# A loop on TensorE for five of the eight batches of the encoder's norm and projection

## The chip, the cores and the metric

The kernel runs on one core of one Trainium2 chip. The metric is the device time of one execution in microseconds, the median of three runs. A core has five engines with an instruction stream each: TensorE (PE, with its weight loads shown apart as PEld), VectorE (DVE), ScalarE (ACT), GpSimd (POOL) and SyncE (SP). They run side by side and wait for each other by semaphores. The instruction streams themselves lie in the memory of the chip and are brought to the engines by transfers of their own, which the profile shows as DMA queue q8, "instruction".

## The reference

A small transformer encodes 8 sequences of 1444 positions of 128 values and decodes 8 sequences of 100. A sparse attention follows that replaces ten rows of each result.

```python
# encoder: B, T, D, H = 8, 1444, 128, 16 heads of 8; float32
eb = _rel_bias(enc_rel, Ts, Ts)          # [H, T, T], by distance, cut at 127
xn = _ln(x, enc_n1_s, enc_n1_b)          # mean, variance, scale, shift
q, k, v = heads of  xn @ w.T + b
attn = softmax(q @ k.T / sqrt(8) + eb)
x = x + (attn @ v) @ w_out.T + b_out
x = x + relu(_ln(x) @ ff1.T + b1) @ ff2.T + b2
# decoder on 100 positions: causal self attention, cross attention to x, feed-forward
# then: the ten best rows of each sequence attend to the original 100 and replace themselves
```

## The kernel before

The program is a list of six phases that run one behind the other; between two of them all engines meet. Each phase gives every engine its own hand-written stream, and a scheduler takes no part: an engine runs its instructions in the order in which the code issues them, and waits where the code says so.

**Norm and projection of the encoder** (`norm_and_project_phase`, L85). The 1444 positions of one batch lie along the free axis in three chunks (484, 484, 476; `NC` is 3), the 128 features on the partitions. TensorE does three things. `norm(b)` (L196) sums over the partitions by a matmul with a constant matrix: three matmuls into `mean_ps` (L200), which wait for the chunk's load (`x_in`) and for the bank to be free (`centred`), and three into `var_ps` (L206). `spread_deviation(b)` (L209) spreads the reciprocal deviations over the partitions into `r_ps` (L213). `project(b)` (L215) makes, for each chunk, q (L220), k (L222) and four v tiles (L226). VectorE subtracts the mean (`xc`, L339), takes the reciprocals and the q, k and v out of PSUM; ScalarE takes the square root and writes the normalized chunk `xn` (L299); GpSimd loads `x`, squares, and splits off the remainders of q and k. On TensorE all eight batches are written out one after the other (L234). GpSimd (L274) and ScalarE (L318) run their part of this phase as loops already.

All matmuls here are float32. The program as built turns each such matmul call into four instructions, two weight loads and two matmuls, and a wait that doesn't fit onto a matmul into one more.

**Attention of the encoder** (`attention_phase`, L478). The work is cut into 128 units, one for each batch and head. TensorE's share of a unit walks over 12 tiles of 121 rows: `first_pass` (L730) makes plain scores into `a_ps` for VectorE, which takes the row maxima (L679); `exponents` (L745, L748) makes the scores again, with the maximum taken off and the near part of the bias added, into `b_ps` for ScalarE, which takes the exponentials (L819, `probs`); `multiply` (L759) multiplies these with the values into `o_ps`. The units are chained: a unit's second half is issued between the first pass of the next. Two units lead in, written out; then TensorE runs 31 rounds of a loop of four units each (L797 to L799); then the last units are written out (L800 on).

Every loop in the program is made by `hinted_loop`:

```python
def hinted_loop(nc, eng, start, end):
    return nc.Fori(start, end, engines=[eng.engine], hint_back_edge=True)
```

It puts a hint with the place of the loop's branch at the loop's head and a compare-and-branch at its end. In the program as built an instruction takes 64 bytes, and one round of the attention loop is 4263 instructions on TensorE, from the head to the branch.

Of the kernel before, what the change touches and what calls it, by code (L numbers as in the profile page):

```python
# [4 lines left out]
B, T, Q, D, H, HD = 8, 1444, 100, 128, 16, 8  # L5
# [47 lines left out]
def hinted_loop(nc, eng, start, end):  # L53

    return nc.Fori(start, end, engines=[eng.engine], hint_back_edge=True)
# [10 lines left out]
def done(n):  # L66

    return n + 1 + NC


def slot_free(n):

    return n + 1


def bank_free(n):

    return n + NC


BAND_AT = {1: (0,), 2: (1, 2)}
STEPS_AT = {3: (0, 1, 2, 3), 4: (4, 5, 6, 7), 5: (8, 9, 10, 11), 6: (12, 13, 14, 15)}


def norm_and_project_phase(nc, m):  # L85
# [5 lines left out]
    with ctx:  # L91
# [37 lines left out]
        def _(sp):  # L129
# [23 lines left out]
            def store_band(s):  # L153

                sp.wait_ge(s_band, s + 1)
                for i in range(4):
                    dst = m.d_band[:, SUB * s:SUB * s + SUB, i, :].rearrange("h r w -> r h w")
                    sp.dma_start(dst, piece[s][SUB * i:SUB * i + SUB, :, :]).then_inc(s_out, 16)
# [7 lines left out]
            for b in range(B):  # L166
# [9 lines left out]
                sp.dma_start(m.d_v[b].rearrange("h p x -> p h x"), v[:, :, :, :].rearrange("p h t d -> p h (t d)")).then_inc(v_st, 16)  # L176
                for s in BAND_AT.get(b, ()):
                    store_band(s)
# [11 lines left out]
        @block.tensor  # L190
        def _(pe):
            for s in (mean, var, q_mm, k_mm, v_mm, spread):
                pe.sem_inc(s, NC)

            def norm(b):
                for c in range(NC):  # L196
                    n, w = b * NC + c, CW[c]
                    pe.wait_ge(x_in[c], 16 * b + 16)
                    pe.wait_ge(centred, bank_free(n))
                    nc.tensor.matmul(mean_ps[:, 0:w], m.mean_w[:, :], x[:, c, 0:w], start=True, stop=True).then_inc(mean, 1)  # L200
                for c in range(NC):
                    n, w = b * NC + c, CW[c]
                    pe.wait_ge(squared, done(n))
                    if c == 0:
                        pe.wait_ge(dev, b + 1)
                    nc.tensor.matmul(var_ps[SUB * c:SUB * c + SUB, 0:CH], m.mean_w[:, 0:SUB], sq[:, c, 0:CH], start=True, stop=True).then_inc(var, 1)  # L206

            def spread_deviation(b):
                pe.wait_ge(recip, b + 2)  # L209
                for c in range(NC):  # L210
                    n, w = b * NC + c, CW[c]
                    pe.wait_ge(scaled, slot_free(n))
                    nc.tensor.matmul(r_ps[:, c, 0:w], pick[SUB * c:SUB * c + SUB, :], sd[SUB * c:SUB * c + SUB, 0:w], start=True, stop=True).then_inc(spread, 1)  # L213

            def project(b):  # L215
                for c in range(NC):
                    n, w = b * NC + c, CW[c]
                    pe.wait_ge(normed, done(n))
                    pe.wait_ge(q_out, bank_free(n))
                    nc.tensor.matmul(q_ps[:, 0:w], m.weight("e_q"), xn[:, c, 0:w], start=True, stop=True).then_inc(q_mm, 1)  # L220
                    pe.wait_ge(k_out, bank_free(n))
                    nc.tensor.matmul(k_ps[:, 0:w], m.weight("e_k"), xn[:, c, 0:w], start=True, stop=True).then_inc(k_mm, 1)  # L222
                    pe.wait_ge(v_out, bank_free(n))
                    for t in range(4):
                        rows = min(KT, w - KT * t)
                        last = nc.tensor.matmul(v_ps[0:rows, D * t:D * t + D], xn[:, c, KT * t:KT * t + rows], m.weight("e_v"), start=True, stop=True)  # L226
                    last.then_inc(v_mm, 1)

            pe.wait_ge(s_first, 16 * (3 + len(ROWV)))
            pe.wait_ge(picked, 2 + NC)  # L230
            norm(0)
            spread_deviation(0)
            pe.wait_ge(s_weights, 16)
            for b in range(B - 1):  # L234
                norm(b + 1)
                project(b)
                spread_deviation(b + 1)
            project(B - 1)
# [1985 lines left out]
```

## Time and profile before

| | us |
|---|---|
| median of three runs | 4749.02 (4748.15 to 4760.29) |
| the profiled execution's own time | 4751.24 |
| its span (first to last instruction) | 4749.6 |
| norm and projection of the encoder | 0 to 258.97 |
| lead-in of the encoder's attention | 258.97 to 350.14 |
| the 31 rounds of TensorE's attention loop | 350.14 to 3462.50 |
| the rest: last units, second half of the encoder, decoder, sparse attention | 3462.50 to 4749.6 |

The profile gives busy time by engine and by stage, the idle time in front of a group of instructions with the event that ended it (the releaser), a list of waits by line, and a timeline. A releaser called "issue" is idle time of an engine in which it waited for no event that the profile shows. Instructions that wait, branch or work on registers are not counted as busy, and the profile shows no row for them. The granted clock of TensorE is 1.00 through the attention loop and 0.78 in the first phase.

### The profile page before, as it was taken

The page shows a single profiled execution, that of the slowest core. Times are in us where ns is not written, and L with a number is a line of the kernel's source. Part 1 is how long each engine was busy: PE and PEld are TensorE (multiplying, and loading weights), DVE is VectorE, ACT ScalarE, POOL GpSimd, SP SyncE. Part 2 cuts the span into 40 slices and gives each one's busy share as a digit, 9 for nine tenths or more (in the row PEclk, how much of TensorE's full clock was granted, in tenths as well). Part 3 has the DMA queues.
Part 4 walks back from the last instruction along what each step waited for, and adds up shares of the span by engine and source line. Part 5 has one row for each costly group of instructions (what it writes and reads, how often), then busy time and mean ns, then how long its engine had stood idle before and what let it go on. Part 6 is the DMA issues. An engine that isn't in the chain of part 4 may idle for free. (4 is left out here: it accounts for less than half of the span.)

```text
span 4749.6 us, 186179 instructions
## 1 busy us (share of the span) xinstructions
PE 4313.1 (91%) x70882; PEld 2343.0 (49%) x70882; DVE 3543.7 (75%) x7486; ACT 3013.6 (63%) x5440; POOL 1347.6 (28%) x2290
## 2 busy tenths in 40 slices
PE   5659999999999999999999999999988886799968
PEld 1225555555555555555555555555544434534436
DVE  6658888888898888888888888888852224677522
ACT  2327777777777777777777777777763331134422
POOL 5643232332323323233332323323212123200000
PEclk7769999999999999999999999999999996689978
DMA  5531111111121111112111121111113323101012
GB/s 140 157 87 47 45 44 44 42 48 41 42 51 39 45 44 45 48 37 49 43 47 41 41 51 38 45 45 45 32 58 123 101 82 78 40 25 30 21 42 66
DMA packets 204278, 259.66 MB, mean 55 GB/s; under 512 B 121036, under 2 KB 162428, under 8 KB 203379
## 3 DMA queue, kind: packets, MB, share of 16 engines
q0 software_dynamic: 91136, 145.97, 12.0%
q1 hardware_dynamic: 112370, 102.51, 8.0%
q8 instruction: 593, 9.72, 0.9%
q14 instruction: 179, 1.46, 0.1%
HBM read 183.82 MB, written 61.86 MB: 52 GB/s over the span
## 5 line engine op out<-in xcount | busy, mean ns | idle before, releaser
L679 DVE CUSTOM_DVE_ANT_0 a_ps<-a_ps,strip 121x722 f32<-121x722 f32 (+1 forms) x3072 | 2747.0, 931 | 383.3 <-PE a_ps L730 267.9
L819 ACT ACTIVATE probs<-b_ps 121x482 f32<-121x482 f32 (+3 forms) x4608 | 2471.5, 571 | 718.1 <-PE b_ps L748 404.5
L745 PE MATMUL b_ps<-queries,keys 111*32 111x482 bf16 (+3 forms) x18432 | 1808.5, 368 | 65.3 <-PE o_ps L759 39.1
L730 PE MATMUL a_ps<-keys,queries 108*32 108x361 bf16 (+1 forms) x24576 | 1551.2, 322 | 57.8 <-DMA v_in<-d_v 30.0
L759 PE MATMUL o_ps<-probs,values 121*32 121x361 f32 x12288 | 1227.3, 467 | 2.3 <-issue 1.9
L730 PEld LDWEIGHTS a_ps<-keys,queries 108*32 108x32 bf16 (+1 forms) x24576 | 582.5, 96 | 655.2 <-DVE tops L679 384.9
L745 PEld LDWEIGHTS b_ps<-queries,keys 111*32 111x32 bf16 (+1 forms) x18432 | 548.8, 96 | 523.6 <-ACT probs L819 306.9
L748 PE MATMUL b_ps<-band,ident 96*32 96x284 bf16 (+40 forms) x8704 | 653.4, 246 | 0.2 <-issue 0.2
L562 POOL DMA_DIRECT2D queries<-d_qp x384 | 223.7, 583 | 1264.0 <-PEq L789 1218.9
L759 PEld LDWEIGHTS o_ps<-probs,values 121*32 121x32 f32 x12288 | 378.0, 111 | 175.5 <-issue 3.5
L679 DVE DVE_READ_ACCUMULATOR2_ANT tops<- 121x1 f32 (+1 forms) x3072 | 432.2, 141 | 0.0
L748 PEld LDWEIGHTS b_ps<-band,ident 96*32 96x32 bf16 (+1 forms) x8704 | 292.4, 97 | 177.3 <-issue 115.7
L1680 ACT ACTIVATE x_probs<-x_s_ps 121x800 f32<-121x800 f32 x192 | 160.9, 838 | 235.5 <-PE x_s_ps L1623 235.5
L1578 PE MATMUL x_m_ps<-x_keys,x_qs 32*100 32x481 f32 (+1 forms) x768 | 261.4, 674 | 2.9 <-POOL x_qs L1554 2.0
L578 POOL CAST pieces<-shift 121x12 bf16<-121x12 f32 x128 | 24.8, 193 | 794.6 <-DVE shift L686 794.6
L563 POOL DMA_DIRECT2D keys<-d_kp x384 | 220.1, 573 | 39.2 <-issue 25.1
L1704 DVE TENSOR_REDUCE x_tops<-x_m_ps 100x1 f32<-100x481 f32 x256 | 156.4, 653 | 61.4 <-PE x_m_ps L1578 61.3
L553 POOL TENSOR_SCALAR strip<-strip,edges 121x1331 f32<-121x1331 f32 (+1 forms) x64 | 189.5, 2961 | 17.4 <-POOL strip L553 9.6
L1620 PE MATMUL x_s_ps<-x_qs,x_keys 32*121 32x400 f32 (+1 forms) x768 | 180.9, 547 | 0.0
L1098 DVE SCALAR_TENSOR_TENSOR c_x<-c_f_ps,vec,c_x 128x484 f32<-128x484 f32 (+1 forms) x24 | 17.3, 719 | 156.5 <-PE c_f_ps L1012 156.5
L1059 ACT ACTIVATE hid<-c_f_ps,vec 128x484 f32<-128x484 f32 (+1 forms) x96 | 63.4, 660 | 76.3 <-PE c_f_ps L1008 71.2
L200 PE MATMUL mean_ps<-x,mean_w 128*128 128x484 f32 (+1 forms) x48 | 41.4, 961 | 75.6 <-DVE xc L339 67.1
(266 smaller groups left out, 3257.2 us busy)
## 6 DMA issues: line engine op xcount, KB each, us to landing
band<-d_band POOLq DMA_DIRECT2D x128, 213.0 KB, 3.1
queries<-d_qp POOLq DMA_DIRECT2D x384, 67.7 KB, 2.6
keys<-d_kp POOLq DMA_DIRECT2D x384, 67.7 KB, 2.8
strip<-in_line POOLq DMA_DIRECT2D x48, 328.0 KB, 3.8
keys<-d_step POOLq DMA_DIRECT2D x128, 101.5 KB, 3.3
d_att<-result SPq DMA_DIRECT2D x512, 11.3 KB
d_vc<-c_vc SPq DMA_DIRECT2D x24, 257.1 KB
x_vals<-d_vc SPq DMA_DIRECT2D x8, 771.4 KB
```

Of the source, the lines that this page charges most:

```text
L553: nc.gpsimd.tensor_scalar(part, part, edges[p:w, side:side + 1], None, ALU.subtract).then_inc(strip_ready[i], 1)
L562: pool.dma_start(queries[j][24 * s:24 * s + 24, 0:T], src).then_inc(loaded[j], 16)
L563: pool.dma_start(keys[j][24 * s:24 * s + 24, :], m.d_kp[b, :, bass.ds(first, HD), :]).then_inc(loaded[j], 16)
L679: nc.vector.tensor_tensor_reduce(out=block_ps, in0=block_ps, in1=strip[i][0:rows, x0:x0 + HALF].rearrange("p (c x) -> p c x", c=2), scale= ...
L730: last = nc.tensor.matmul(a_ps[p:p + w, 2 * half + c, 0:KC], queries[j][0:A_ROWS, KT * t + p:KT * t + p + w], keys[j][0:A_ROWS, HALF * hal ...
L745: last = nc.tensor.matmul(b_ps[p:p + w, c, 0:QL[c]], keys[j][0:ROWS, KT * t + p:KT * t + p + w], queries[j][0:ROWS, QS[c]:QS[c] + QL[c]], ...
L748: last = nc.tensor.matmul(b_ps[p:p + w, c, a - QS[c]:z - QS[c]], ident3[:, 0:w], band[j][:, i, w0:w0 + z - a], start=False, stop=True, ski ...
L759: last = nc.tensor.matmul(o_ps[32 * q:32 * q + 32, 0:QC], values[j][0:rows, t, :], probs[0:rows, t % 2, QC * q:QC * q + QC], start=(t == 0 ...
L819: nc.scalar.activation(probs[0:rows, t % 2, QS[c]:QS[c] + QL[c]], b_ps[0:rows, c, 0:QL[c]], ACT.Exp).then_inc(exp_out, 1)
L1578: nc.tensor.matmul(m_ps[0:Q, bank, 0:w], qs[v % XSLOTS][32 * g:32 * g + 32, k, :], keys[v % XSLOTS][32 * g:32 * g + 32, lo:lo + w], start= ...
L1620: nc.tensor.matmul(s_ps[0:rows, g, 0:GHEADS * Q], keys[j][32 * g:32 * g + 32, KT * t:KT * t + rows], qs[j][32 * g:32 * g + 32, :, :].rearr ...
L1680: nc.scalar.activation(probs[n % 2][0:rows, 2 * i:2 * i + 2, :], s_ps[0:rows, 2 * i:2 * i + 2, 0:GHEADS * Q], ACT.Exp).then_inc(exp_out, 1)
```

## The change

TensorE's stream of the first phase is no longer written out for all batches. Behind the first norm comes a loop of five rounds over `norm(b + 1)`, `project(b)`, `spread_deviation(b + 1)`; the two steps for b = 5 and 6 and the last projection stay written out. The other engines' streams are as they were.

```diff
+LOOPED = 5
 BAND_AT = {1: (0,), 2: (1, 2)}
...
             spread_deviation(0)
             pe.wait_ge(s_weights, 16)
-            for b in range(B - 1):
+            with hinted_loop(nc, pe, 0, LOOPED) as b:
+                norm(b + 1)
+                project(b)
+                spread_deviation(b + 1)
+            for b in range(LOOPED, B - 1):
                 norm(b + 1)
                 project(b)
                 spread_deviation(b + 1)
```

In the loop `b` lives in a register. Every wait for a count that depends on it needs the count worked out first, so register instructions stand among the waits. The following rows are TensorE's instructions in order, with the semaphores that each waits for (their names begin with `p1_` in this phase). First the kernel before, from the last v tiles of batch 0 over the spread of batch 1 to the means of batch 2:

```order
L226 MATMUL v_ps<-w,xn 121x128 x2
L226 MATMUL v_ps<-w,xn 113x128
L213 MATMUL r_ps<-sd,pick 128x484 [waits p1_scaled,p1_recip]
L213 MATMUL r_ps<-sd,pick 128x484 [waits p1_scaled]
L213 MATMUL r_ps<-sd,pick 128x476 [waits p1_scaled]
L200 MATMUL mean_ps<-x,mean_w 128x484 [waits p1_centred,p1_x_in0]
L200 MATMUL mean_ps<-x,mean_w 128x484 [waits p1_centred,p1_x_in1]
L200 MATMUL mean_ps<-x,mean_w 128x476 [waits p1_centred,p1_x_in2]
```

The changed kernel at the loop's end (its lines stand one further down up to the loop), from the spread to the branch and, behind it, the first means that are written out again:

```order
L213 REGISTER_ALU [waits p1_recip]
L214 MATMUL r_ps<-sd,pick 128x484 [waits p1_scaled]
L213 REGISTER_ALU
L214 MATMUL r_ps<-sd,pick 128x484 [waits p1_scaled]
L214 MATMUL r_ps<-sd,pick 128x476 [waits p1_scaled]
L235 REGISTER_ALU
L235 COMPARE_AND_BRANCH
L201 MATMUL mean_ps<-x,mean_w 128x484 [waits p1_centred,p1_x_in0]
```

The same kernel at the loop's head, where each round after a taken branch goes on:

```order
L235 BRANCH_PREFETCH_HINT
L235 ISA
L200 ISA [waits p1_x_in0]
L201 MATMUL mean_ps<-x,mean_w 128x484 [waits p1_centred]
L200 REGISTER_ALU [waits p1_x_in1]
L201 MATMUL mean_ps<-x,mean_w 128x484 [waits p1_centred]
L200 REGISTER_ALU [waits p1_x_in2]
L201 MATMUL mean_ps<-x,mean_w 128x476 [waits p1_centred]
```

What moved: between a batch's spread and the next batch's means stand a register instruction, a branch, a hint and two further register instructions, and between the means one register instruction each, which now carries the wait for the load; the matmuls themselves and their order are the same.

In the program as built, one batch written out is 27 matmul calls of four instructions and 8 waits, 116 instructions. The loop's body is the same 108 matmul and load instructions, 2 waits, 14 register instructions, the hint and the branch, 126, and one instruction sets its counter. So five batches take 127 instructions in place of 580, and everything that follows on TensorE, the attention loop too, stands 453 instructions (28,992 bytes) earlier in the stream. The rows of the attention phase on TensorE, and those of every other engine, are unchanged in kind, number and order.

## Rows read from the trace of the kernel before

**Rows 1.** The page's head and its DMA queues: span, and the transfers of instructions.

```profile
span 4749.6 us, 186179 instructions
...
q8 instruction: 593, 9.72, 0.9%
```

**Rows 2.** Busy time by stage: the first phase and the attention loop.

```profile
core 0: us, PE busy (x) PEld busy (x) DVE busy (x) ACT busy (x) POOL busy (x), PEclk, DMA share, GB/s
0.00:258.97 258.97, 145.82 (x432) 60.65 (x432) 159.48 (x177) 79.38 (x129) 161.31 (x148) 0.78 0.54 151
...
350.14:3462.50 3112.36, 3036.36 (x62008) 1697.78 (x62004) 2765.45 (x6201) 2455.09 (x4590) 970.29 (x1885) 1.00 0.18 44
```

**Rows 3.** TensorE's waits in the first phase, 0 to 258.97 us.

```profile
engine line waited for: us in total, times, longest us
PE mean_ps L200 <- DVE xc L339: 67.1, 16, 19.3
```

**Rows 4.** Timeline around one batch's start: second-last means' matmul, and VectorE's subtraction.

```profile
179.19 1.08 PE L200 MATMUL mean_ps<-x,mean_w 128*128 128x484 f32 x2
...
185.77 0.64 DVE L339 TENSOR_TENSOR xc<-x,mean_ps 128x484 f32<-128x484 f32 x1
```

**Rows 5.** TensorE's waits from 345 to 3480 us, around the attention loop.

```profile
PE b_ps L745 <- PE o_ps L759: 38.7, 124, 0.3
PE b_ps L745 <- ACT probs L819: 20.4, 30, 1.0
PE a_ps L730 <- DVE tops L679: 8.4, 21, 2.6
PE b_ps L745 <- issue: 4.3, 13, 0.5
PE a_ps L730 <- issue: 2.8, 9, 0.7
PE o_ps L759 <- issue: 1.9, 1, 1.9
```

**Rows 6.** TensorE's timeline where the attention loop's first round ends.

```profile
start us, us, engine line op out<-in xcount [idle before <-releaser]
...
450.70 0.81 PE L759 MATMUL o_ps<-probs,values 121*32 121x361 f32 x8
452.20 0.39 PE L745 MATMUL b_ps<-queries,keys 111*32 111x482 bf16 x4 [0.70 <-ACT probs L819]
```

**Rows 7.** DMA from 449.2 to 450.5 us: busy tenths in 40 slices, and queues.

```profile
DMA  9000000000000000000000000000000000000000
...
q8 instruction: 1, 0.02, 5.9%
```

**Rows 8.** DMA from 450.5 to 452.55 us.

```profile
DMA packets 0, 0.00 MB, mean 0 GB/s; under 512 B 0, under 2 KB 0, under 8 KB 0
```

**Rows 9.** DMA over the whole attention loop, 350.14 to 3462.5 us: the instruction queue.

```profile
q8 instruction: 527, 8.63, 1.2%
```

**Rows 10.** TensorE's timeline behind the loop's last branch, in the written-out units that follow.

```profile
3463.43 0.40 PE L745 MATMUL b_ps<-queries,keys 111*25 111x482 bf16 x4
3463.63 0.27 PE L748 MATMUL b_ps<-band,ident 96*25 96x254 bf16 x4
3463.73 0.49 PE L730 MATMUL a_ps<-keys,queries 108*32 108x361 bf16 x8
3464.04 0.38 PE L745 MATMUL b_ps<-queries,keys 111*32 111x482 bf16 x4
3464.25 0.49 PE L730 MATMUL a_ps<-keys,queries 108*32 108x361 bf16 x8
3464.56 0.38 PE L745 MATMUL b_ps<-queries,keys 111*32 111x480 bf16 x4
3464.77 0.79 PE L759 MATMUL o_ps<-probs,values 113*32 113x361 f32 x6
3467.49 0.79 PE L759 MATMUL o_ps<-probs,values 113*32 113x361 f32 x2 [1.93 <-issue]
```

## The prediction

> **What bounds the kernel now.** I read the page's head, then busy time by stage, then TensorE's waits in the two stages that the change can touch, and last the timeline and the DMA at single places. The profiled execution has a span of 4749.6 us [rows 1] and an own time of 4751.24, 2.2 above the median of 4749.02; all that follows is a difference, and I set it against the median.
>
> In the first phase, whose code is edited, TensorE is busy for 145.82 of 258.97 us [rows 2] and isn't the bound. Its largest wait is that of the means for VectorE's `xc`, 67.1 us in 16 pieces [rows 3]. In the stage that isn't edited it is the other way round: TensorE is busy for 3036.36 of the attention loop's 3112.36 us, VectorE for 2765.45, ScalarE for 2455.09, with the granted clock at 1.00 [rows 2]. An idle stretch of TensorE there is time of the kernel. So the question is whether code that becomes shorter in the first phase does something to the 76 us in which TensorE stands in the loop.
>
> **What TensorE's idle time in the loop is.** Four kinds matter [rows 5]: 38.7 us in 124 pieces of 0.3 at the start of units, behind `o_ps`; 20.4 us in 30 pieces of 0.68, put down to ScalarE's `probs`; 8.4 us on VectorE's `tops`; and "issue", 4.3 and 2.8 us in the loop (22 pieces) and one piece of 1.9 behind it. Thirty is the number of times that a loop of 31 rounds jumps back, and the piece at the end of the first round stands exactly there: the last matmuls of the round end at 451.51 (450.70 and 0.81), the first of the next begins at 452.20 [rows 6]. A wait for `probs` would have no reason to be late once in four units and always at the jump. I read it as TensorE's sequencer waiting for its instructions.
>
> The transfers bear this out. Each instruction packet is 9.72 MB by 593, 16.4 KB [rows 1], which is 256 instructions of 64 bytes. The loop has 527 of them [rows 9], 17.0 a round, and one round of 4263 instructions touches 17 blocks of 256. So each round is brought in anew, the loop's head too. One packet starts at 449.2 us, in the first slice of its window, and takes 5.9% of 16 engines for 1.3 us, which is 1.23 us on one of them; it ends at 450.4 [rows 7]. None follows until after the jump [rows 8]. That packet is the block of the loop's head: it was asked for about 2 us before TensorE ran dry, and 1.8 us after its end the first matmul from it ran.
>
> **Where the jump stands in its block.** Behind the last jump, which isn't taken, TensorE stands for 1.93 us for "issue", in the middle of a group of eight matmuls that has no wait there [rows 10]. That is a block's end whose successor had not come, since what had been fetched ahead was the loop's head. From the branch to it are 38 matmuls [rows 10], with a weight load each 76 instructions, and two waits, 78. So the block ends 78 instructions behind the branch, and the branch is number 178 of 256 in its block. The pieces of "issue" inside the loop agree: mapped onto the program, they stand a multiple of 256 instructions from this place.
>
> **The change part by part.** (1) *The first phase.* Register instructions, a hint and a branch come between a batch's spread and the next means. Behind the spread TensorE has little to do: in the batch around 180 us its first means' matmuls start at 179.19 and last to 180.27, and the next can't start before VectorE's `xc`, which begins at 185.77 [rows 4]. So 5.5 us lie over the loop's end and its head. The loop's 126 instructions fall into one block, so a round needs no transfer. If they did, one refill of the size of the 0.68 above would still fit into the 5.5. The register instructions between the q, k and v matmuls stand where TensorE waits for others too. I take 0, with ±0.5 for what is not covered; no row shows such an instruction's price, and 16 waits of 67.1 us in all [rows 3] are the cover. Without cover, 14 of them in five rounds at, say, 0.05 us would be 3.5 us; that is the outer bound.
>
> (2) *The place of the attention loop.* Its code stands 453 instructions earlier, 256 and 197, so within its block everything moves forward by 256 − 197 = 59. The branch goes from 178 to 237, the head from 12 to 71, and a round still touches 17 blocks. What counts is when the head's packet is asked for. At the loop's pace the last block's first instruction runs 178 / 42.5 = 4.2 us before the jump (the pace follows below), at 447.3, so the packet of 449.2 [rows 7] begins 1.9 us into that block. That is as elsewhere: mapped onto the program, the packets of a round begin 2.1 to 3.6 us after the first instruction of the block that runs (medians of the blocks), at about its middle. The time goes by the block, not by the branch, so the request stands 59 instructions further ahead of the branch than now. With a pace of 4263 instructions in 3112.36 / 31 = 100.4 us, 42.5 a us, that is an estimated 1.39 us. The idle to be covered is 0.68 on average and 1.0 at most [rows 5], so all 30 pieces go: −20.4 us. What is late next: after the jump the head's block gives 185 instructions before its successor is needed, 4.4 us, against 244 now. If that packet too begins when the block is half used, 57 instructions in, it starts 1.3 us after the jump and is of use 3.0 us later (452.20 − 449.2), at 4.3; that is close, and I put what may come of it to (4). VectorE is at 89% of the loop and ScalarE at 79% [rows 2], so the freed 0.65% don't hit them.
>
> (3) *Behind the loop.* The block's end now comes 19 instructions behind the branch, not 78. TensorE runs dry (78 − 19) / 42.5 = 1.4 us sooner, and the packet comes no sooner: +1.4 us, once.
>
> (4) *The other 16 block ends of a round.* Each falls on other instructions. Now 22 of some 500 passages cost anything, 7.1 us together [rows 5]. What decides is how fast the 256 instructions before an end are used up. None may be late, −7, or three times as many, +14. I take 0, since the mix of matmuls in the loop stays the same.
>
> Sum: 4749.0 − 20.4 + 1.4 = 4730.0, with −7.5 and +14.5 for (1) and (4): the forecast's own range is 4722 to 4744, its likely part 4726 to 4735.
>
> A rule speaks against the change as such: by the Trainium skill, page "Runtime: NRT & Kernel Launch", section "Instruction fetch mechanics", blocks are fetched ahead only in sequence, and a taken branch whose target isn't in the window of two blocks stalls for a fetch, a reason to write code out. On the block's size the trace agrees (16.4 KB); a fetch that begins 2 us before the jump's stall does not fit "only in sequence". By that rule the idle would not depend on the branch's place, which is the first rival.
>
> **The rivals.** *The idle at the jump stays.* If the 20.4 us are what the row names, a wait for ScalarE's `probs`, or if the head is only asked for when the branch itself is reached, the place in the block changes nothing. For it speaks the row's name; against it the 30, the place, and the packet before the jump [rows 5 to 7]. Time: 4749.0 + 1.4 = 4750. The same time comes out where the gain is real, but two of the block ends turn late by 0.3 us (the size of the present pieces) in each of 31 rounds, +18.6.
>
> *The new loop costs.* If rows 4 mislead and the loop's edges lie on the path, each of five branches with 0.68 and the register instructions with 3.5, the first phase grows by some 7 us. Without the gain: 4756; with it: 4737.
>
> *Slower: the jump has slipped past its block's end.* The place 237 leaves 19 instructions to the end. If my count of the block's place is wrong by 20 or more (an alignment of the stream, an instruction that takes no place), the branch lies among the first of a new block, and the head is asked for only just before it is needed. By the pace, a branch at 0 to 20 in place of 178 loses 158 to 178 instructions of lead, 3.7 to 4.2 us, with nothing to cover them: 30 × 4.0 = +120, 4869. It decides from a miscount of 19 on; a miscount that leaves the branch short of the end changes nothing, because the lead of 1.39 us less the 0.68 to be covered leaves 30 instructions to spare.
>
> **How the numbers follow.** About 0.3%, 14.2 us, is what a measurement of this kernel tells from no change, so faster means under 4734.8. Forecast 0.62, of which 0.57 lie below 4734.8 and 0.05 between there and 4744 (block ends that get worse). Idle stays or is eaten up 0.22, at 4744 to 4751. The new loop costs 0.06, half of it with the gain. Slipped past the end 0.10. Faster 0.57, same 0.05 + 0.22 + 0.06 = 0.33, slower 0.10. The range 4722 to 4756 holds the first three cases, 0.90, less some tails; shortened to 4722 to 4752, which takes in the bounds of (1) and (4) and the first rival, it holds somewhat over 0.8. The slower case lies outside.
>
> **What the changed profile would show.** If (2) is right, the row of `b_ps` waiting for `probs` 30 times is gone, the first matmul of a round follows the last of the one before within some 0.1 us, and the loop's stage is 20 us shorter at unchanged busy time. A packet would start some 2.5 us before the jump or earlier. If (3) is right, the one "issue" piece behind the loop is 3.3 us and stands 19 instructions behind it. If (1) is right, the first phase still ends at 258.97 ± 0.5. I am wrong if the 30 pieces are there at 0.68 (first rival) or at 4 to 5 us (last), if "issue" exceeds 20 us in the loop, or if the first phase ends above 262.

## The result: 31 us faster, and where the time went

The changed kernel takes 4717.67 us (4714.92 to 4719.21, four runs), the kernel before 4748.59 beside it; the ratio is 0.993, with an interval of 0.9912 to 0.9949. The forecast was 4730, 19 us less; the gain is 31.

The profiled execution, the page's head:

```profile
span 4717.6 us, 186230 instructions
...
q8 instruction: 591, 9.68, 0.9%
```

It is 32.0 us shorter than [rows 1], with two instruction packets less. Up to 258.9 us TensorE's queue q8 moves two packets where it moved three, so the rounds of the new loop brought none of their own. The first phase is as it was. TensorE's largest wait there, in the first 258.97 us, beside [rows 3]:

```profile
PE mean_ps L201 <- DVE xc L344: 67.0, 16, 19.2
```

To see the attention loop apart, I cut both traces at the first and at the last branch of TensorE's loop, 30 rounds. Busy time by stage, before:

```profile
core 0: us, PE busy (x) PEld busy (x) DVE busy (x) ACT busy (x) POOL busy (x), PEclk, DMA share, GB/s
...
450.38:3462.50 3012.12, 2938.14 (x60008) 1642.47 (x60000) 2675.86 (x6001) 2375.88 (x4441) 937.35 (x1824) 1.00 0.18 44
3462.50:4749.60 1287.10, 1078.80 (x7694) 565.94 (x7682) 564.30 (x986) 459.02 (x689) 176.56 (x190) 0.87 0.21 61
```

and after:

```profile
449.52:3429.09 2979.57, 2929.91 (x60008) 1647.67 (x60003) 2674.16 (x6001) 2377.02 (x4442) 939.91 (x1824) 1.00 0.18 44
3429.09:4717.60 1288.51, 1082.13 (x7694) 568.30 (x7686) 564.58 (x986) 459.28 (x689) 176.86 (x190) 0.87 0.21 61
```

Up to the first branch the change saves 0.9 us, in the 30 rounds 32.55, and behind the last branch it loses 1.4. The 32.55 and the 1.4 are in code that wasn't edited, and in the same instructions. TensorE's waits around the loop, 345 to 3480 us, answer to [rows 5]:

```profile
PE b_ps L750 <- PE o_ps L764: 40.0, 126, 0.3
PE a_ps L735 <- DVE tops L684: 9.1, 23, 3.0
PE a_ps L735 <- issue: 2.6, 1, 2.6
PE b_ps L750 <- issue: 0.4, 1, 0.4
PE b_ps L753 <- issue: 0.3, 1, 0.3
```

The 30 pieces put down to `probs` are gone, and of "issue" 0.7 us are left inside the loop. The first jump, beside [rows 6]:

```profile
449.85 0.80 PE L764 MATMUL o_ps<-probs,values 121*32 121x361 f32 x8
450.52 0.39 PE L750 MATMUL b_ps<-queries,keys 111*32 111x482 bf16 x4
```

From the start of the round's last group to the next round's first matmul it was 1.50 us and is 0.67. Behind the loop's last branch, which isn't taken:

```profile
3430.05 0.40 PE L750 MATMUL b_ps<-queries,keys 111*25 111x482 bf16 x4
3430.25 0.27 PE L753 MATMUL b_ps<-band,ident 96*25 96x254 bf16 x4
3433.14 0.49 PE L735 MATMUL a_ps<-keys,queries 108*32 108x361 bf16 x8 [2.61 <-issue]
```

Eight matmuls and their weight loads run before the engine goes dry, where in [rows 10] it was 38. The block's end stands where it was counted, 19 instructions behind the branch.

**The sum, instruction by instruction.** I laid the 2000 matmuls of a round side by side in both traces and took the mean time from each one's start to the next one's start. A round takes 1.08 us less. Of this, 0.86 lies in the one step over the jump. With 20 instructions to either side of a block's end counted to it, the steps around the old ends give 0.68 back, those around the new ones cost 0.20, and everything else costs 0.27. Times 30: 25.9, 20.5, −5.9 and −8.0, together 32.5. The split of the last three hangs on that count: with 10 to 30 instructions to either side the old ends give 0.57 to 0.75 a round. Their net doesn't: 0.22 a round, 6.7 us.

### The profile page after: what moved, and what is told of

Its sections match the earlier page's. It is cut to its first block and busy times, and to the rows that moved or that the text cites. A ratio compares the mean times of both kernels' runs of the same rounds, so it can differ in the third digit from the quotient of the medians.

```text
span 4717.6 us, 186230 instructions
## 1 busy us (share of the span) xinstructions
PE 4308.5 (91%) x70882; PEld 2350.3 (50%) x70882; DVE 3543.5 (75%) x7486; ACT 3015.3 (64%) x5440; POOL 1351.3 (29%) x2290
## 5 line engine op out<-in xcount | busy, mean ns | idle before, releaser
L753 PE MATMUL b_ps<-band,ident 96*32 96x284 bf16 (+42 forms) x8704 | 657.9, 247 | 0.4 <-issue 0.3
```

Of the source, the lines that this page charges most:

```text
L753: last = nc.tensor.matmul(b_ps[p:p + w, c, a - QS[c]:z - QS[c]], ident3[:, 0:w], band[j][:, i, w0:w0 + z - a], start=False, stop=True, ski ...
```

## The experiments

The theory is that the place of TensorE's attention loop against the blocks of 256 instructions makes the time, and the loop in the first phase only shifts it. The rival is that the first phase, or the shorter stream, makes it. A semaphore increment ahead of the attention phase's first wait, where TensorE idles, shifts the loop by one instruction. As long as it is hidden in that idle time it costs nothing: with 59 the first score matmul starts at 282.67 us, before at 282.49.

**The shift without the loop.** The kernel before, with

```diff
+        spaced = sem("a_spaced")
...
+            for _ in range(59):
+                pe.sem_inc(spaced, 1)
             pe.wait_ge(constants_in, 16 * (2 * SLOTS + 1))
```

> The kernel before, its first phase written out, with 59 semaphore increments on TensorE ahead of the attention phase's first wait (TensorE idles there for over 20 us, so they cost nothing by themselves). The attention loop's branch stands at 237 of its block, as in the changed kernel. Theory (the place of the attention loop against the blocks of 256 instructions is all there is to it): the time of the changed kernel, 4714 to 4722, the 30 pieces behind the jump gone, a round at 99.3 us. Rival (the loop in the first phase, or the shorter stream as such, makes the gain): 4745 to 4752, a round at 100.4 us.

Measured: 4716.64 us against 4743.87, ratio 0.9927 (0.9905 to 0.9948). A program that is 59 instructions longer has the whole gain. Its waits around the loop:

```profile
PE b_ps L748 <- PE o_ps L762: 40.2, 126, 0.3
PE a_ps L733 <- DVE tops L680: 8.6, 22, 2.7
```

Nothing waits for `probs`; the round differs from the changed kernel's by 0.05 us.

**The loop without the shift.** The changed kernel with `range(197)` at the same place.

> The changed kernel with 197 semaphore increments on TensorE at the same place, which puts the attention loop's branch back to 178 of its block, as before. Theory: the gain is gone, 4745 to 4753, 30 pieces of 0.7 us at the jump again, a round at 100.4 us. Rival (the loop in the first phase makes the gain): 4714 to 4722.

Measured: 4754.27 us, ratio 1.0017 (1.0005 to 1.0029), 1.3 us above the expected range. The 197 increments were not all hidden: the first score matmul starts at 296.28 where it was 282.49, and 7 us of that are left at the first branch. The 30 rounds take 3012.8 us against 3012.12 before, and the wait is back under its old name:

```profile
PE b_ps L753 <- ACT probs L827: 19.1, 30, 1.0
PE a_ps L738 <- issue: 4.7, 12, 0.9
```

The rival falls with these two: the loop in the first phase is worth nothing, the shift everything.

**Past the block's end.** The kernel before with `range(98)`.

> The kernel before with 98 increments at that place: the branch slips past its block's end, to place 20 of the next. Theory (the request for the loop's head goes by the block, about a fixed time after its entry): the lead is 158 instructions or 3.7 us shorter than before, with nothing to cover it, 30 x 3.7 = +111 us, 4845 to 4875; up to 40 us more if the block behind the head, needed after 146 instructions, is late too. Rival (the request goes by the branch itself, a fixed time ahead of it, or only when it is reached): 4740 to 4755.

Measured: 4878.02 us (two runs, 4850.99 and 4905.05), ratio 1.0268 (1.0197 to 1.034), 3 us above the theory's range, with runs 54 us apart. TensorE's waits in the shorter one, which was profiled:

```profile
PE b_ps L748 <- issue: 90.8, 30, 3.4
```

The same 30 jumps, now 3.0 us of idle each, and now the profile says "issue". Nothing about ScalarE differs; the releaser's name hung on whatever event came last in the shorter gap. So the row of 20.4 us in [rows 5] was never a wait for `probs`.

**One batch more in the loop.** `LOOPED = 6` in the changed kernel.

> The changed kernel with six batches in the loop in place of five: 116 instructions fewer, so the attention loop's branch stands at 121 of its block and its head at 211. Theory: 116 instructions less lead than in the changed kernel, 57 less than before, 1.35 us a round more than before: 4749 + 40 = 4789; and with only 45 instructions from the head to the block's end, up to 1.9 us a round more, 4847. Rival (a longer loop in the first phase is what helps): 4708 to 4718.

Measured: 4961.62 us, ratio 1.0444 (1.0413 to 1.0475): the rival is out, and the theory is 115 us short. TensorE's waits in the loop, first the jump with the others like it, then the end of the head's block 45 instructions on (which also ends part of the waits put down to `tops`):

```profile
PE b_ps L750 <- issue: 71.0, 32, 2.8
PE a_ps L735 <- DVE tops L684: 38.2, 40, 2.3
...
PE a_ps L735 <- issue: 21.9, 13, 2.3
```

Against the changed kernel a round is 8.1 us longer: 2.6 over the jump, 2.3 around the head block's end, and 3.2 in other steps, most of them matmuls that were slower behind these two. Busy time around one jump shows why; the third value from the right is the granted clock:

```profile
760.00:769.90 9.90, 9.89 (x205) 6.51 (x201) 8.84 (x20) 7.61 (x15) 1.62 (x6) 1.00 0.16 39
769.90:773.00 3.10, 0.53 (x12) 0.05 (x8) 1.12 (x4) 0.51 (x1) 0.00 (x0) 1.00 0.00 0
773.00:777.00 4.00, 2.22 (x36) 1.12 (x40) 1.23 (x3) 1.04 (x3) 0.00 (x0) 0.62 0.01 4
777.00:781.00 4.00, 3.68 (x40) 1.32 (x36) 1.62 (x4) 2.19 (x4) 0.60 (x1) 0.50 0.09 14
781.00:785.00 4.00, 4.00 (x53) 1.82 (x49) 2.10 (x7) 1.92 (x4) 2.93 (x6) 0.60 0.30 64
785.00:790.00 5.00, 5.00 (x117) 2.70 (x105) 4.49 (x10) 3.84 (x8) 1.50 (x3) 1.00 0.41 111
```

TensorE stands for most of 3.1 us and for part of the next 4, and from there until about 784 its clock is at 0.5 to 0.6, near its lower level of 1.2 GHz. The expectation had no term for it.

**Three batches in the loop.** `LOOPED = 3`.

> The changed kernel with three batches in the loop in place of five. The attention loop's branch stands at 213 of its block, its head at 47. Theory: what counts is the place; by the size seen at 178 (0.86 us a jump) and a pace of 42.5 instructions a us the stall at 213 is 0.0 to 0.1 us, so the gain is there as with five: 4714 to 4724. Rival (each looped batch brings a share of the gain): three fifths of 31 us, 4730.

Measured: 4741.02 us (ten runs), ratio 0.9987 (0.9977 to 0.9997). Both were wrong: hardly any gain. The jump is there almost as before:

```profile
PE b_ps L750 <- ACT probs L824: 17.2, 30, 1.0
```

0.76 us a jump over the changed kernel, where the mean pace had said 0.0 to 0.1. This miss had to be cleared up; it is taken up below.

**Without the hint.** The kernel before, with

```diff
-            with hinted_loop(nc, pe, 0, (NU - 4) // SLOTS) as it:
+            with nc.Fori(0, (NU - 4) // SLOTS, engines=[pe.engine]) as it:
```

> The kernel before with the hint for the back edge left out of TensorE's attention loop and of no other; the branch stands at 177. Theory (the hint is what has the head's block fetched ahead, and without it the head is asked for when the branch is reached, as where the branch stood at 20 and 121): 2.6 to 3.2 us a jump in place of 0.86, and up to 1 us a round of lower clock behind it: 4795 to 4843. Rival (fetching ahead is purely sequential and the hint does nothing): 4740 to 4755.

Measured: 4834.02 us, ratio 1.018 (1.015 to 1.0211), within the theory's range.

```profile
PE b_ps L745 <- issue: 78.1, 30, 2.9
```

2.8 us over the jump, in place of 0.86. The hint does fetch the head ahead, against the rule of the Trainium skill (page "Runtime: NRT & Kernel Launch", section "Instruction fetch mechanics") that fetching ahead is purely sequential. What that section says of a taken branch whose target isn't there, a stall for a fetch, is what this run shows.

**All seven steps in the loop.** `LOOPED = 7`.

> The changed kernel with all seven steps in the loop. The attention loop's branch stands at 5 of its block, its head at 95. Theory: the head is asked for only when the branch is reached, 3.2 us a jump as where it stood at 20, and about 1 us a round more for the clock and the block behind the head: 4717 + 30 x 4.1 = 4840, slower than the kernel before. Rival (more batches in the loop, more gain): 4705 to 4717.

Measured: 4858.02 us, ratio 1.0231 (1.0205 to 1.0256), 18 us more than was worked out, with 3.2 us a jump as expected. So the number of looped batches decides nothing by itself: three give next to nothing, five 31 us, six and seven are slower than none by 110 us and more.

**The place set by the language.** The kernel before with

```diff
-            with hinted_loop(nc, pe, 0, (NU - 4) // SLOTS) as it:
+            with nc.Fori(0, (NU - 4) // SLOTS, engines=[pe.engine], hint_back_edge=True, head_slot={pe.engine: 55}) as it:
```

> The kernel before, all written out, with TensorE's attention loop placed by the language: its first instruction at place 55 of a block whatever stands ahead, so the branch at 221. Theory: the whole gain without the loop in the first phase, 4710 to 4722. Rival (the changed first phase has a part in it): 4725 to 4749.

Measured: 4717.4 us, ratio 0.9936 (0.9919 to 0.9952). The same gain, with the first phase written out. As the language states the place, code ahead of the loop should not undo it; no run with other code ahead was made.

**The miss at 213.** The trace also holds the sequencer's own records, which the views don't print: when it reaches the branch and the register instructions ahead of it, and when each instruction packet starts. No record says what a packet holds: as the head's I take the last one that starts before the branch ends. Medians of 29 jumps in each run, and in the last column the mean of all 30:

| branch at | run | packet starts, from the branch's start | branch takes | last matmul to first, start to start (mean) |
|---|---|---|---|---|
| 5 | all seven looped | +1.01 | 3.57 | 3.52 |
| 20 | 98 increments | +1.02 | 3.52 | 3.49 |
| 121 | six looped | +0.64 | 3.09 | 2.88 |
| 177 | no hint | +1.02 | 3.36 | 3.07 |
| 178 | before | −1.16 | 1.39 | 1.14 |
| 213 | three looped | −1.26 | 1.19 | 1.04 |
| 221 | language's place | −2.09 | 0.45 | 0.32 |
| 237 | after | −2.18 | 0.45 | 0.28 |

From 178 to 213 the packet starts 0.1 us earlier, from 213 to 221 0.8 us. The sequencer doesn't walk at 42.5 instructions a us; it stands at waits and runs in bursts between them. Ahead of the loop's branch its register instructions at distances of 136, 119, 86, 77, 60, 51 and 34 stand at −2.9, −2.3, −2.2, −1.9, −1.1, −1.0 and −0.3 us in the changed kernel. The request itself is in no record. Where the head seems to be asked for at the branch (5, 20 and no hint), the packet starts 1.0 us later. With that delay all rows fit if the request is made when the sequencer passes about place 96 (93 to 101) of the branch's block: at 178 that is 77 to 85 ahead of the branch, −2.2 to −1.9 there, at 213 112 to 120, still −2.3, and at 221 it is 120 to 128, in the stretch that the sequencer enters at −3.1 to −2.9 and leaves, after a wait, at −2.3; the request there is at −3.1. The old reading, a time "by the block", was right; the pace by which I turned places into time was not. Three runs for this.

*Three batches and 8 increments,* the branch at 221:

> Three batches in the loop, as where the branch stood at 213 and the gain failed, with 8 semaphore increments on TensorE ahead of the attention phase: the branch at 221. New theory (the head is asked for when TensorE's sequencer passes about place 96 of the branch's block, and the sequencer goes in bursts between its waits; at 213 that place lies behind a wait near the loop's end, at 221 ahead of it, 0.8 us earlier): the whole gain with three batches, 4714 to 4724, no pieces of 0.6 us at the jump. Rival (three looped batches bring less than five, wherever the loop stands): 4736 to 4744.

Measured: 4725.29 us, ratio 0.9959 (0.9943 to 0.9975). The jump is gone (0.03 us over the changed kernel's) and the 30 rounds take 2981.7 us, 17.5 less than at 213. The median is 1.3 us above the range. Of the 6.2 us that its profiled execution takes over the changed kernel's, 2.1 lie in the 30 rounds and 4.3 behind the last branch (1292.8 us, 1288.5 in the changed kernel); the run at 213 has 1292.2 there too, and I didn't trace why. Around the loop:

```profile
PE b_ps L753 <- issue: 6.8, 14, 2.1
```

*35 increments, all written out,* the branch at 213:

> The kernel before, all written out, with 35 increments: the branch at 213. New theory: the jump costs what it did with three batches in the loop at that place, 0.76 us in place of 0.86, and the time is 4736 to 4745. Rival (the lead grows by the mean pace of 42.5 instructions a us, and the miss with three batches came from the first phase): 0.0 to 0.1 us a jump, 4714 to 4724.

Measured: 4737.85 us (median of nine runs, 4732.92 to 4791.38; the longest pulls up the ratio), ratio 1.0 (0.9972 to 1.0027). 0.72 us a jump, with no loop in the first phase:

```profile
PE b_ps L748 <- ACT probs L822: 16.2, 30, 0.9
```

So the miss came from the place.

*13 increments in the changed kernel,* the branch at 250:

> The changed kernel with 13 increments: the branch at 250 of its block, the last place or so that the argument leaves, with the most lead. New theory: nothing is left to gain at the jump, and the head's successor is needed 13 instructions sooner; the time is that of the changed kernel within the block ends' lot, 4710 to 4724, with a packet 2.1 us or more ahead of the branch. Rival (six places from the end the branch is taken to be in the next block already): 3.2 us a jump, about 4850.

Measured: 4727.5 us, ratio 0.9964 (0.9951 to 0.9977). The packet starts 2.99 us before the branch and the jump costs nothing, but the median is 3.5 us above the range and 10 above the changed kernel. A round takes 0.33 us longer than in the changed kernel: around this run's block ends 0.50 longer, most of it at two places, with 0.23 given back where only the changed kernel has ends. Some of it hides under another name, as the unit starts' row shows (40.0 in the changed kernel):

```profile
PE b_ps L753 <- PE o_ps L767: 48.6, 125, 0.6
```

None of the runs beats the changed kernel beyond its spread.

## Why the prediction was too small

*The bound and the mechanism of (2)* were right: TensorE's idle time in the loop was the place to look at, the 30 pieces were the sequencer's wait for the loop's head, and the shift of 59 removed them. Runs with the shift alone and with the loop alone show it.

*The size of (2)* failed: −20.4 us, which was 30 times the idle that the row shows. A jump cost 0.86 us, the 30 of them 25.9, so the term was 5.5 short, and it had been given no bounds. Idle is counted from the modelled end of a matmul, here 0.47 us after its start, while the next one, when nothing holds it up, starts 0.28 us after it. A stall of 0.86 thus shows as 0.68, and a stall of under 0.2 doesn't show at all: it is booked as busy. The busy time of the loop fell by 8.2 us with the same instructions at the same clock, where the forecast had it unchanged.

*The size of (4)* failed by the same error. I had 7.1 us of "issue" as all that block ends cost, and took no change. Counted as above, their steps cost some 20 us more than the same steps without an end, and the new places cost 6; with 8 us lost in other steps, the net is −6.7. The bound of −7 below was just wide enough by chance, since what bounded it was the visible part. Either miss alone would have left the time within 4722 to 4752 (4724.5 or 4723.3); both together carried it out.

*(1)* held: waits of 67.0 for 67.1, and the whole stretch up to the first branch is 0.9 us shorter. *(3)* held in place, 19 instructions, but not in time. It took the packet to come no sooner; behind the last branch the packet starts at +1.32 us where it started at +2.36, so the piece grew only from 1.93 to 2.61 where 3.3 was expected, and start to start from 2.40 to 2.86, 0.46 us. That the whole stretch behind the last branch is 1.4 us longer is luck: with the shift alone, whose loop ends at the same place, it is 1286.0 us, shorter than before.

*The lead* in (2), 59 instructions at a mean pace, 1.39 us: the packet moved by 1.02 (from −1.16 to −2.18), enough only because the branch had passed 213. The "30 instructions to spare" were wrong: with 24 fewer, at 213, nearly the whole gain on the jump fails. My chances held no case for that; with it the first rival would have had more.

*The rivals.* The idle that stays didn't come, and the row's name on which it stood was the weakest of evidence. The new loop costs nothing on the path. The slipped branch, run on purpose, gave 4878 where 4869 was worked out, by luck: the two runs lie 54 us apart, and the parts are others. A jump costs 2.3 us more than before, not 4.0, because by the table the branch itself asks for the head at the latest. In the profiled run the 30 rounds take 108.8 us more than before, 70 of them at the jumps and 38 in slower steps elsewhere, as the granted clock fell there too (0.98 over the 30 rounds, 1.00 before). Busy time of that run in the 3.6 us behind one jump:

```profile
760.40:764.00 3.60, 3.60 (x40) 2.01 (x40) 1.95 (x4) 1.71 (x3) 0.00 (x0) 0.53 0.02 5
```

## What to carry to other kernels

On an engine that is the bound, look for idle pieces whose count is the number of a loop's jumps, and count where the branch stands in its block of 256 instructions before judging any edit to the code ahead of it: the edit's own work may be worth nothing and its length 30 us, or minus 210. Fix the place of such a loop (the language can) so that the next edit doesn't move it. And size a stall on a pipelined engine by start to start, against the same instructions where nothing stalls, since the idle that a profile prints starts at a modelled end.

## What the runs showed of the hardware

With the hint, the packets start as if a loop's head were asked for when TensorE's sequencer passes about place 96 of the block with the branch, and at the branch itself if that stands earlier. On that reading the packet starts 1.0 us after the request. It takes 0.9 to 1.4 us, and the branch ends 1.4 us after it (medians of 1.40 to 1.43 in the runs that stalled). Where the packet starts only behind the branch, a jump costs 2.6 to 3.2 us. One stall of 3.2 us (98 increments) was followed by a granted clock of 0.53 over 3.6 us; two stalls within 5 us (six batches) by 0.50 to 0.62 for some ten us, which cost more than either of them. In the 3.6 us behind a jump the mean granted clock lay under 0.9 at 23 of the 30 jumps with a stall of 3.2 us (98 increments), at 12 of 30 with 2.8 (no hint), and at none of 30 with 0.86, where it stayed at 1.00. That the request comes at place 96, rather than at any place from 93 to 101, is fitted to the eight places of the table, not tried place by place.
